# Transposing the exponentials of an attention kernel by DMA instead of by TensorE

### Which function is being tuned?

```python
h = concatenate([embed(x), txt], axis=1)               # 32 x 144 x 192
n = layernorm(h)
Q, K, V = per head: W_Q n, W_K n, W_V n                # 12 heads of 64
S = softmax((Q K^T + causal_mask) / sqrt(64))          # 144 x 144 a head
h = h + W_O (S V)
h = h + moe(layernorm(h))                              # 8 experts, 768 wide, top 2
```

### What does the change do?

Each unit's high parts, low parts and image part lie side by side in one tile `pp`. One DMA transpose per unit, issued by SyncE, writes `pt` from it. TensorE's transposes and VectorE's copies of them are gone, and so is the use of the PSUM banks. `pp` and `pt` have four buffers (NPB), each with its own semaphore. `vi` has one buffer for each row half in place of two for both; its loads are issued in two lots of six. The load of the next input stands later in SyncE's order.

```diff
-        vi = sb("vi", [P, 2, 2, 2, 4, 3, DH + 1], F16, att)
+        vi = sb("vi", [P, 2, 2, 4, 3, DH + 1], F16, att)
-        ph = sb("ph", [P, 2, 3, P], F16, att)
-        pl = sb("pl", [P, 2, 3, P], F16, att)
-        pi = sb("pi", [P, 2, 2, 4, IT], F16, att)
-        pt = sb("pt", [P, 2, 7, P], F16, att)
+        pp = sb("pp", [P, NPB, 7, P], F16, att)
+        ph, pl = pp[:, :, 0:3, :], pp[:, :, 3:6, :]
+        pi = pp[:, :, 6, :].rearrange("p n (t r c) -> p n t r c", t=2, r=4)
+        pt = sb("pt", [P, NPB, 7, P], F16, att)
...
+        def turns(p, u):
+            return 8 // NPB * p + u // NPB + 1
...
-            def transpose_p(off, u):       # TensorE, its calls in the order too
...
             def pv(off, u):
-                wait(pe, "ptv", 8 * p + u + 1)
+                wait(pe, f"ptt{u % NPB}", 16 * turns(p, u))
...
-            def evac(off, u):              # VectorE, its calls in the order too
...
             def cast(off, u):              # ScalarE; cast_i alike
-                wait(a, "ptd", 8 * p + u - 1)
+                wait(a, f"ptt{u % NPB}", 16 * (turns(p, u) - 1))
...
+            def turn_p(off, u):
+                p = s - off
+                if not live(p):
+                    return
+                n = 7 if isb(p) else 6
+                wait(sp, "pll", 8 * p + u + 1)
+                if isb(p):
+                    wait(sp, "pli", 8 * (p - 2) + u + 1)
+                wait(sp, "pvd", 8 * p + u + 1 - NPB)
+                sp.dma_start(pt[:, u % NPB, 0:n, :], pp[:, u % NPB, 0:n, :].rearrange("p n c -> p (n c)"),
+                             transpose=True).then_inc(S[f"ptt{u % NPB}"], 16)
...
-            load_h(-2)
+            if s == -1:
+                load_h(-2)
+            turn_p(2, 6)
+            turn_p(2, 7)
             load_res(1)
-            load_vi(0)
+            for u in range(3):
+                turn_p(1, u)
+            load_vi(1, 1)
+            turn_p(1, 3)
+            turn_p(1, 4)
+            if s >= 0:
+                load_h(-2)
+            turn_p(1, 5)
+            load_vi(0, 0)
             store_v(0)
             store_h(2)
```

More of the change, by code:

```diff
@@ L63 @@
 NQ = 12
+NPB = 4
 def head_of(pos):
@@ L579, in build @@
         selt = sb("selt", [P, 4, NE, 8], F32, att)
-        names = """hin_ld hres_ld stat rst xna xnh x16r xtp xte pjd pjh pjl sd mxd exd phd phi pli pll ptd ptv pvd
-            rid ond ash asl atp ata atv wod h1d st2 l2r l2n l2h l2l x2p x2e rtd dld erd mhd cud cpd sld sldi dspi dsp outd vil vst
+        names = """hin_ld hres_ld stat rst xna xnh x16r xtp xte pjd pjh pjl sd mxd exd phd phi pli pll ptt0 ptt1 ptt2 ptt3 pvd
+            rid ond ash asl atp ata atv wod h1d st2 l2r l2n l2h l2l x2p x2e rtd dld erd mhd cud cpd sld sldi dspi dsp outd vil0 vil1 vst
             kcp kic lgd init chain pchain""".split()
@@ L734, in scores @@
                 mm.then_inc(S["sd"], 1)
-            def transpose_p(off, u):
[L737 to L749, removed]
             def pv(off, u):
@@ L760, in pv @@
                     wait(pe, "pjl", 10 * p + 7 + u // 2)
-                if u == 0:
-                    if isb(p):
-                        wait(pe, "vil", 16 * 12 * (p - 1))
+                if g == 0 and isb(p):
+                    wait(pe, f"vil{j}", 16 * 6 * (p - 1))
                 z = u % 2 * 195
@@ L766, in pv @@
                     for w in range(2):
-                        pe.matmul(ops[:, z:z + 195], pt[:, u % 2, 6, :],
-                                  vi[:, q, j, w, g, :, :].rearrange("p r d -> p (r d)"), start=w == 0, stop=False)
+                        pe.matmul(ops[:, z:z + 195], pt[:, u % NPB, 6, :],
+                                  vi[:, j, w, g, :, :].rearrange("p r d -> p (r d)"), start=w == 0, stop=False)
                 for r in range(3):
@@ L771, in pv @@
                     st = not isb(p)
-                    pe.matmul(o, pt[:, u % 2, r, :], v16[:, q, j, 0, 3 * g + r, :], start=st, stop=False)
-                    pe.matmul(o, pt[:, u % 2, r, :], v16[:, q, j, 1, 3 * g + r, :], start=False, stop=False)
-                    mm = pe.matmul(o, pt[:, u % 2, 3 + r, :], v16[:, q, j, 0, 3 * g + r, :], start=False,
+                    pe.matmul(o, pt[:, u % NPB, r, :], v16[:, q, j, 0, 3 * g + r, :], start=st, stop=False)
+                    pe.matmul(o, pt[:, u % NPB, r, :], v16[:, q, j, 1, 3 * g + r, :], start=False, stop=False)
+                    mm = pe.matmul(o, pt[:, u % NPB, 3 + r, :], v16[:, q, j, 0, 3 * g + r, :], start=False,
                                    stop=st or r == 2)
@@ L863, in step_pe @@
                 pv(2, 5)
-                transpose_p(2, 6)
-                transpose_p(2, 7)
                 item(0, 2)
@@ L874, in step_pe @@
                 router(3)
-                transpose_p(1, 0)
-                transpose_p(1, 1)
                 transpose_a(2, 1, 0)
@@ L884, in step_pe @@
                 pv(1, 1)
-                transpose_p(1, 2)
-                transpose_p(1, 3)
                 item(0, 7)
@@ L892, in step_pe @@
                 pv(1, 3)
-                transpose_p(1, 4)
                 item(0, 9)
-                transpose_p(1, 5)
                 transpose_x(-1)
@@ L899, in step_pe @@
             else:
[L900 to L907, removed]
@@ L908, in step_pe @@
-                count(2); pv(0, 3); transpose_p(0, 5); pv(0, 4); transpose_p(0, 6); transpose_a(0, 0, 0); pv(0, 5); transpose_a(0, 0, 1)
-                transpose_p(0, 7); pv(0, 6); transpose_r(1); pv(0, 7); router(1); transpose_a(0, 1, 0); transpose_a(0, 1, 1); merge(0, 0)
+                scores(1, 0); transpose_a(2, 0, 0); pv(2, 5); item(0, 0); item(0, 1); scores(1, 1)
+                transpose_a(2, 0, 1); pv(2, 6); pv(2, 7); transpose_r(3); scores(1, 2); pv(1, 0)
+                router(3); item(0, 2); transpose_a(2, 1, 0); pv(1, 1); item(0, 3); transpose_a(2, 1, 1)
@@ new lines, in step_pe @@
+                scores(1, 3); merge(2, 0); merge(2, 1); item(0, 4); scores(0, 0); pv(1, 2); pv(1, 3)
+                item(0, 5); count(3); pv(1, 4); transpose_a(1, 0, 0); item(0, 6); pv(1, 5)
+                transpose_a(1, 0, 1); scores(0, 1); pv(1, 6); pv(1, 7); transpose_r(2); item(0, 7);
+                item(0, 8); router(2); pv(0, 0); scores(0, 2); transpose_a(1, 1, 0); pv(0, 1); transpose_a(1, 1, 1)
+                item(0, 9); merge(1, 0); scores(0, 3); merge(1, 1); pv(0, 2);
+                count(2); pv(0, 3); pv(0, 4); transpose_a(0, 0, 0); pv(0, 5); transpose_a(0, 0, 1)
@@ L910, in step_pe @@
+                pv(0, 6); transpose_r(1); pv(0, 7); router(1); transpose_a(0, 1, 0); transpose_a(0, 1, 1); merge(0, 0)
                 merge(0, 1); count(1); transpose_r(0); router(0); count(0)
@@ L923, in rowmax @@
                                 X, ALU.max, negate=True).then_inc(S["mxd"], 1)
-            def evac(off, u):
[L926 to L932, removed]
             def inv(off, b):
@@ L1306, in step_dve @@
                 next_ids(4)
-                evac(2, 6)
                 norm(2, 2)
-                evac(2, 7)
                 evac_a(2, 0)
@@ L1322, in step_dve @@
                 top(3)
-                evac(1, 0)
                 low(0, 3)
@@ L1330, in step_dve @@
                 evac_a(2, 1)
-                evac(1, 1)
                 low(0, 5)
@@ L1339, in step_dve @@
                 chosen(3)
-                evac(1, 2)
                 norm(1, 0)
-                evac(1, 3)
                 total(3)
@@ L1359, in step_dve @@
                 norm(1, 1)
-                evac(1, 4)
-                evac(1, 5)
                 counted(3)
             else:
[L1364 to L1367, removed]
@@ L1368, in step_dve @@
-                top_at(3); low(0, 1); evac(1, 2); inv(1, 0); evac(1, 3); norm(1, 0); chosen(3); shift(3)
+                norm_h(3); low(1, 9); rowmax(1, 0); rowmax(1, 1); inv(2, 2); norm(2, 2); both(4)
+                pick(4); inv_both(4); slot(4); fill(4); address(4); start_at(3); send_to(4)
+                next_ids(4); place_img(4, 0); place_img(4, 1); rowmax(1, 2); rowmax(1, 3); evac_a(2, 0); inv(2, 3);
+                norm(2, 3); low(0, 0); rowmax(1, 4); logits(3); rowmax(1, 5); top(3); place_img(4, 2)
@@ L1369, in step_dve @@
+                top_at(3); low(0, 1); inv(1, 0); norm(1, 0); chosen(3); shift(3)
                 one_hot(3); evac_a(2, 1); place_img(4, 3); place_img(4, 4); rowmax(1, 6); rowmax(1, 7); low(0, 2); low(0, 3)
                 place_img(4, 5); total(3); inv_total(3); place_img(4, 6); residual(2); shares(3); stats2(2); both(3)
-                aggr2(2); inv_both(3); var_h(2); fill(3); low(0, 4); rowmax(0, 0); inv(1, 1); evac(1, 4)
-                norm(1, 1); rowmax(0, 1); counted(3); evac(1, 5); norm_h(2); low(0, 5); evac(1, 6); inv(1, 2)
@@ L1373, in step_dve @@
-                evac(1, 7); norm(1, 2); evac_a(1, 0); rowmax(0, 2); rowmax(0, 3); inv(1, 3); pick(3); norm(1, 3)
```

(49 more changed lines are left out.)

### Where does the old version spend its time?

The page is one execution under the profiler, slowest core; times in us unless marked ns, Lnnn a source line. Parts: engine busy times, 40 slices in busy tenths (PEclk is TensorE's granted clock), DMA queues, the critical chain, the costliest instruction groups (busy, mean ns, idle before and its releaser), DMA issues. The chain is left out here.

```text
span 817.7 us, 25417 instructions
## 1 busy us (share of the span) xinstructions
PE 725.8 (89%) x9539; PEld 607.0 (74%) x9539; DVE 645.1 (79%) x1848; ACT 587.3 (72%) x1383; POOL 510.5 (62%) x612
## 2 busy tenths in 40 slices
PE   3599489999999999999999999988408999999994
PEld 3599367888888888888888888776305777777774
DVE  6883378899999999999999999998654666667651
ACT  1866268888888888888888888876235766767761
POOL 7846525566577877778777777767650454445455
PEclk9799799999999999999999999999857999999998
DMA  8954113111011212112121213410006656665333
GB/s 281 231 139 89 48 60 106 36 39 41 12 47 52 56 31 56 49 48 71 28 53 49 57 37 104 127 31 19 23 19 187 133 116 146 147 148 93 32 34 34
DMA packets 97034, 63.60 MB, mean 78 GB/s; under 512 B 48046, under 2 KB 91547, under 8 KB 96656
## 3 DMA queue, kind: packets, MB, share of 16 engines
q1 hardware_dynamic: 85648, 51.24, 24.0%
q0 software_dynamic: 11264, 10.74, 8.2%
HBM read 39.60 MB, written 24.15 MB: 78 GB/s over the span
## 5 line engine op out<-in xcount | busy, mean ns | idle before, releaser
L1606 POOL TENSOR_TENSOR pl<-p,ph 128x384 f16<-128x384 f32 x144 | 131.0, 916 | 51.1 <-ACT ph L1448 50.2
L1936 POOL DMA_INDIRECT out<-y,tok x56 | 91.6, 1636 | 111.9 <-DVE y L1904 93.4
L1430 ACT ACTIVATE p<-sps,nm 128x144 f32<-128x144 f32 (+1 forms) x432 | 129.4, 391 | 17.4 <-DVE nm L922 15.2
L1915 DVE TENSOR_TENSOR h<-g,h 128x432 f16<-128x432 f32 x96 | 58.4, 608 | 69.4 <-ACT h L1866 69.0
L686 PE MATMUL pj<-xt,wqkvh 128*128 128x256 f16 x648 | 107.6, 275 | 4.6 <-DVE qk L960 3.4
L1655 POOL DMA_INDIRECT xg_d<-rows,sli x64 | 66.2, 1034 | 43.9 <-DVE sli L1250 33.6
L932 DVE COPY pt<-ptp 128x896 f16<-128x896 f16 (+1 forms) x144 | 86.5, 606 | 0.9 <-PE ptp L748 0.2
L922 DVE TENSOR_REDUCE nm<-sps 128x3 f32<-128x432 f32 (+1 forms) x144 | 81.7, 589 | 3.3 <-PE sps L732 3.1
L686 PE MATMUL pj<-xt,wqkvl 128*128 128x256 f16 x432 | 83.2, 275 | 0.0
L960 DVE SCALAR_TENSOR_TENSOR qk<-pj,qk 128x512 f16<-128x512 f32 x108 | 72.1, 681 | 13.1 <-ACT qk L1413 13.1
L1413 ACT ACTIVATE qk<-pj 128x512 f16<-128x512 f32 x108 | 65.1, 627 | 22.5 <-PE pj L686 22.4
(11 more groups left out here) (251 smaller groups left out, 2396.2 us busy)
## 6 DMA issues: line engine op xcount, KB each, us to landing
stage<-in_L_ffn_w SPq DMA_DIRECT2D x16, 384.0 KB, 6.0
xg_d<-zbuf SPq DMA_DIRECT2D x8, 588.0 KB, 6.1
xg<-xg_d SPq DMA_DIRECT2D x8, 588.0 KB, 4.2
stage<-in_L_ffn_w SPq DMA_DIRECT2D x8, 576.0 KB, 6.1
out<-h SPq DMA_DIRECT2D x36, 96.0 KB
vi<-vimg_d SPq DMA_DIRECT2D x192, 16.2 KB
hin<-in_txt SPq DMA_DIRECT2D x16, 192.0 KB, 3.0
hres<-in_txt SPq DMA_DIRECT2D x16, 192.0 KB, 3.2
```

Of the source, the lines that this page charges most:

```text
L1430: i = a.activation(p32[:, u % 2, r, lo:SEQ], sps[u % 2][:, r * SEQ + lo:(r + 1) * SEQ], ACT.Exp, bias=nm[:, u % 2, r:r + 1])
L1606: g.tensor_tensor(pl[:, u % 2, :, :], p32[:, u % 2, :, IT:SEQ], ph[:, u % 2, :, :], ALU.subtract).then_inc(S["pll"], 1)
L1936: g.indirect_dma_start(out, bass.IndirectOffsetOnAxis(ap=tok[0:n, 1 - par, u, :], axis=0), y2[0:n, 1 - par, u, :], None, compute_op=ALU.ad ...
```

### How fast was the old version?

| | |
|---|---|
| median of 3 runs | 820.41 us |
| span of the profiled execution | 817.7 us |
| busy, share of the span: PE / DVE / ACT / POOL | 89% / 79% / 72% / 62% |
| TensorE weight loads (overlapping) | 74% |
| all DMA, mean rate | 78 GB/s |
| steady loop, about | 140 to 540 us |
| drain of the loop | 540 to 610 us |
| experts | 610 to 818 us |

### What was expected?

The prediction took SyncE's DMA queue to become the limit, 27.0 us a period against 24: 48 us more over about 16 periods, less some 10 us in the drain, gave about 858 us, range 775 to 960.

### Did it help?

Change in run time: +4.0%.

The changed kernel takes 853.72 us (median of 4 runs, 850.98 to 856.7) against 820.48 us on the same chip: ratio 1.0404, 95% interval 1.0375 to 1.0433. The profiled execution spans 848.9 us, against 817.7 us before.

A forecast was written before the change was run, and what follows sets the result against it.

The forecast's parts named there:

- TensorE sets the pace, and its transposes and VectorE's copies are on the path: Steady loop: TensorE busy throughout 24 us, VectorE 23.06 us; the change takes 3.2 and 4.9 us a period off them.
- The period is 24 us, and without the transposes 20.8 us would be the floor: Steady loop: TensorE's 24 us a period would fall to 20.8 us if transposed data always lie ready.
- SyncE's queue holds 10.4 us of other issues a period, and every wait in it holds up what stands behind it: SyncE's in-order queue, each period: 8.3 us issuing value loads plus 2.1 us for five other transfers; waits delay later entries.
- Issuing lasts as long as moving, 2.1 us a unit, so the queue needs 27.0 us and is full: SyncE's queue: transposes add 16.6 us a period to 10.4 us, making 27.0 us against 24, so it becomes the limit.
- 3 us more in each of 16 periods, 48 us: Steady loop: the full SyncE queue lengthens each of about 16 periods by 3 us, 48 us in all.
- 10 us less in the drain: End of the loop: some 10 us saved, as VectorE loses its evictions of transposed data there.
- The rival: a transpose of 1.2 us or less of the queue, its flight hidden, 784 us: Loop: four buffers hide the flight, period about 22 us, 2 us saved in 18 periods; chance of over 0.2% faster 0.40.

### Why the time came out so, and where the prediction was right and wrong

The change made the kernel 4% slower (820.5 to 853.7 us), mainly because a transpose now waits its turn in SyncE's one in-order queue behind loads whose data were needed only later. A period below is the time of the loop for one pair, with eight units of attention and one transpose by DMA each; the drain is the end of the loop, from the result store of the 14th of 18 pairs to the expert stage. The main cause is the order of that queue: with every transfer kept and only the twelve loads of image values of a pair put at other places in that order, the kernel took 813.9 us, 40 us less, and TensorE's waits for transposed data between 160 and 480 us fell from 35.6 to 4.5 us. With one of the two lots of loads moved it took 829.4 us; with the loads left out after the first text pair, 806.4 us; with the experts' first weight loads moved out of the drain, 838.4 us.

Point by point:

- **TensorE sets the pace, and its transposes and VectorE's copies are on the path.** Right for the two together: TensorE was busy 323.0 of 325 us in the loop before, and with the transposes left out altogether, and no copies, the kernel took 794.2 us, 25 us less than before. What each of the two is worth by itself is not shown.
- **The period is 24 us, and without the transposes 20.8 us would be the floor.** Wrong in size. A 24 us window in which TensorE was busy throughout was taken for a period; the result stores of 13 pairs give 26.11 us. Without transposes a period took 24.54 us, with TensorE busy 23.2 us of it. The gain to be had was 1.6 us a pair, not 3.2.
- **SyncE's queue holds 10.4 us of other issues a period, and every wait in it holds up what stands behind it.** Right but for the count, and this is what decided. The sum counted five transfers beside the value loads where the timeline has four, so it is about 10.0 us. In the changed kernel a transpose ready at 334.6 us was issued at 338.7 us, behind six value loads of 3.8 us, and one ready at 346.3 us at 350.0 us.
- **Issuing lasts as long as moving, 2.1 us a unit, so the queue needs 27.0 us and is full.** This step failed. A transpose takes 1.24 us to issue; eight of them and about 10 us of the rest are some 20 us a period, and SyncE waited for GpSimd 84.5 of 320 us (160 to 480 us). The measured period of 27.46 us is near the 27.0 us of that sum by chance: the queue was not full but badly ordered, and in another order the same issues fitted a period of 24.97 us. A packet took 25 ns, not 37.
- **3 us more in each of 16 periods, 48 us.** Mis-sized: 27.46 - 26.11 = 1.35 us, or 17.5 us in the 13 periods that were measured.
- **10 us less in the drain.** Wrong in sign: 8.7 us more. VectorE did lose its copies there, but weight loads of the experts stood ahead of transposes at two places, where TensorE waited 5.3 and 7.0 us. Two things that the prediction had no term for came with them. The transposes landed 4.5 to 5.3 us after their issue at the first place, and up to 6.3 us at the second, against 3.5 us in the loop; and after each wait TensorE's granted clock was 0.50 for 2.4 us or more, the lower of its two levels, where it had been 1.00. With these loads moved the drain took 115.8 us in place of 129.9, against 121.1 us before the change, so about half of the gain that was forecast there appears.
- **The rival: a transpose of 1.2 us or less of the queue, its flight hidden, 784 us.** The issue, 1.24 us, is at that bound; what was missing was the hiding. The 784 us lie below even the 794.2 us of the kernel with no transposes at all.

So the forecast of 858 us was close to the 853.7 us measured by luck, as errors cancelled: the loop lost less than the 48 us of the sum, while the drain lost 8.7 us where a gain of 10 us was forecast, and 5.1 us were lost ahead of the first store, where nothing was.

Part of the delay is the transpose itself. With three of seven blocks the landing fell from 3.5 to 2.8 us at the same issue, and the kernel took 834.2 us in place of 853.7 us. The page "VectorE: DVE Perf Modes" of the Trainium skill (section "The three transpose paths") gives 1309 ns for a 128x128 block of bf16 by DMA and 390 ns by TensorE. The order of the two paths is the same here, 3.5 us to landing for seven blocks against 0.40 us on TensorE and 0.61 us for the copy, though one block of many costs less than either figure, by an estimate from these rows: 0.17 us by DMA ((3.5 - 2.8)/4) and 0.06 us on TensorE (0.40/7). The page "DMA: Bandwidth & Descriptors" of the Trainium skill (section "Rules for kernel authors") advises to issue a DMA early and to wait for it late. For the transposes the run with the other order agrees, with 40 us; for the value loads early was not best, as one of their two lots was issued later there.

Open: the 5.1 us by which the first pair's store came later (2.3 us with no transposes, 4.0 us with the loads in the other order) were not taken apart. In the drain, the place of the weight loads in the queue and their packets on the DMA engines were moved together, and what each cost is not shown. The single buffer of image values by itself, in the kernel before, was not tried; it was kept in the order that is faster than before. The two changes of order, of the value loads and of the weights, were not tried together.

### What carries over to other kernels?

Moving work from a compute engine to DMA puts it into an in-order queue, and whatever stood there without hurting anyone, prefetches above all, now stands ahead of work on the path. Write down for each transfer when it becomes ready and when it is needed, and put those with slack into the queue's idle time; here that was worth 40 us, more than the whole loss. Read a period from an event that recurs over many rounds, not from one busy window, and where a sum comes out right check its terms.

### What did the runs show of the hardware that was not expected?

The issue of a DMA transpose on SyncE hardly depends on its size: 1.196 us for three blocks, 1.238 us for six or seven. Landing does, 2.8 against 3.5 us. In the loop the median landing hardly moved: 3.4 us with the value loads gone (DMA share 0.59 from 155 to 480 us), 3.5 us at shares of 0.60 and 0.68. Right behind large weight loads it did, to 5.2 us at a share of 0.94 (513.17 to 521.37 us of the changed kernel). Six value loads of 16.2 KB took 3.8 us to issue, about as long as three transposes of 224 KB.
